# Softplus of a selective scan: from VectorE to ScalarE and GpSimd

**Profile.** One profiled execution on the slowest core, in us unless ns is written; L12 is line 12 of the kernel. 1 busy time (PEld: TensorE's weight loads), 2 busy tenths in 40 slices (PEclk: granted clock), 3 DMA queues, 4 the chain that ended last, 5 costly groups with the idle time before them and its releaser, 6 DMA issues.

```text
span 5866.3 us, 54013 instructions
## 1 busy us (share of the span) xinstructions
PE 4076.3 (69%) x13272; PEld 1950.5 (33%) x13272; DVE 4714.0 (80%) x3981; ACT 3541.7 (60%) x3840; POOL 3867.1 (66%) x2948
## 2 busy tenths in 40 slices
PE   6856666668785666666868566666677866666667
PEld 4422322234442222322444222232244422222234
DVE  4489999994448999999444999999944499999984
ACT  4477777752447777775244777777524477777752
POOL 2089999980208999998020899999702089999970
PEclk9889898989797989899989798989998979898998
DMA  0021122210002122121000222222100022121110
GB/s 22 7 68 63 66 65 62 68 49 8 7 7 67 63 68 65 62 68 49 8 7 9 68 65 65 65 63 67 46 8 7 15 64 65 62 68 64 64 46 6
DMA packets 106450, 273.67 MB, mean 47 GB/s; under 512 B 21188, under 2 KB 21188, under 8 KB 104996
## 3 DMA queue, kind: packets, MB, share of 16 engines
q1 hardware_dynamic: 105668, 266.43, 14.5%
q10 hardware_dynamic: 448, 3.54, 0.2%
HBM read 263.99 MB, written 5.90 MB: 46 GB/s over the span
## 4 chain that ended last, share of the span: by engine, by line
DVE 32%; issue 30%; PE 26%; ACT 6%; POOL 4%; DVEq 1%; DMA 0%; ACTq 0%; POOLq 0%; SPq 0%
PE psum L730 13%; DVE work L1172 12%; DVE psum L1158 8%; PE psum L893 4%; PE psum L854 3%; DVE work L1119 3%; POOL work L445 2%; DVE work L1134 2%; ACT work L651 2%; PE psum L809 2%; PE psum L778 1%; PE psum L875 1%; DVE work L1182 1%; ACT work L642 1%; POOL work L464 1%
## 5 line engine op out<-in xcount | busy, mean ns | idle before, releaser
L445 POOL TENSOR_TENSOR work<-work 128x768 f32<-128x768 f32 x1152 | 2150.6, 1872 | 54.4 <-ACT work L651 54.4
L893 PE MATMUL psum<-work,packed_weights 128*128 128x512 f32 (+1 forms) x4608 | 1931.3, 547 | 94.1 <-DVE work L1143 46.9
L875 PE MATMUL psum<-b_c_split_rows,state_selectors 96*128 96x512 bf16 x3312 | 903.1, 358 | 1315.5 <-DVE work L1172 1266.5
L642 ACT ACTIVATE work<-work,neg_a 128x768 f32<-128x768 f32 x1152 | 1025.0, 929 | 1012.2 <-PE psum L893 1009.1
L1172 DVE TENSOR_TENSOR_SCAN work<-work,small,psum 128x768 f32<-128x768 f32 x768 | 1387.8, 1807 | 41.8
L464 POOL TENSOR_TENSOR work<-work,c_rows_spread 128x768 f32<-128x768 f32 x648 | 1176.4, 1815 | 115.3 <-DVE work L1172 111.8
L893 PEld LDWEIGHTS psum<-work,packed_weights 128*128 128x128 f32 x4608 | 886.2, 214 | 934.7 <-issue 821.7
L1158 DVE TENSOR_TENSOR psum<-work,psum 128x768 f32<-128x768 f32 x1152 | 1082.6, 940 | 37.8 <-POOL work L445 34.4
L651 ACT ACTIVATE work<-work,small,neg_a 128x768 f32<-128x768 f32 x1152 | 1076.8, 1015 | 7.6 <-DVE work L1134 2.6
L875 PEld LDWEIGHTS psum<-b_c_split_rows,state_selectors 96*128 96x128 bf16 x3312 | 222.4, 102 | 1942.8 <-DVE work L1172 1709.1
L1172 DVE TENSOR_TENSOR_SCAN work<-work,psum 128x768 f32<-128x768 f32 x384 | 671.0, 1747 | 14.6 <-ACT work L642 8.9
(11 more groups left out here) (137 smaller groups left out, 4077.3 us busy)
## 6 DMA issues: line engine op xcount, KB each, us to landing
c_rows_spread<-c_rows SPq DMA_DIRECT2D x1296, 192.0 KB, 3.3
scan_input<-in_x SPq DMA_DIRECT2D x4, 864.0 KB, 6.4
out<-work ACTq DMA_DIRECT2D x4, 864.0 KB, 4.8
work<-in_xpw SPq DMA_DIRECT2D x4, 648.0 KB, 4.0
c_rows<-dt_and_c_rows SPq DMA_DIRECT2D x8, 288.0 KB, 2.7
packed_weights<-in_pack SPq DMA_DIRECT2D x1, 979.5 KB
b_c_split_rows<-in_masks SPq DMA_DIRECT2D x4, 236.2 KB
back_weights<-in_back SPq DMA_DIRECT2D x1, 600.0 KB
```

What stands on the lines that cost most here:

```text
L445: nc.gpsimd.tensor_tensor(ring(G, t), ring(G, t), u(UX[r % 2], PC), ALU.mult)\
L642: f(ring(A, t), u(DL[r % 2], PC), ACT.Exp, scale=NA[:, k:k + 1]).then_inc(a_ready.sem, 1)
L875: last = mm(PS[:, bank + c0 // 512, 0:cw], spread, PBC[:, 2 * s + which, at + c0:at + c0 + cw], start=True, stop=True)
L893: last = mm(PS[:, Y_BANK + c0 // 512, 0:cw], ident, ring(A, t)[:, c0:c0 + cw], start=(n == 0), stop=(n == NSTATE - 1), skip_group_check=True)
```

**Timings so far.**

- median of 3 runs: 5875.87 us (5866.28 to 5877.02)
- profiled execution: 5868.37 us, span 5866.3 us
- granted TensorE clock, mean: 0.89
- VectorE busy: 4714.0 us, 80%
- TensorE busy: 4076.3 us, 69%
- GpSimd busy: 3867.1 us, 66%
- ScalarE busy: 3541.7 us, 60%

**Computes.**

```python
dlt = jnp.einsum('bkrl,kdr->bkdl', dlt, dt_proj_w) + dt_proj_b[None, :, :, None]
dlt = jax.nn.softplus(dlt)
dA = dlt[..., None] * A_log[None, :, :, None, :]
phi = jnp.exp(-jnp.cumsum(dA, axis=3))
dbx = dlt[..., None] * jnp.swapaxes(b, 2, 3)[:, :, None] * xs[..., None]
h = phi * jnp.cumsum(dbx / (phi + 1e-12), axis=3)
y = jnp.einsum('bkdln,bknl->bkdl', h, c) + Ds[None, :, :, None]
```

**Change tried.** VectorE's two operations of softplus go. ScalarE takes |z| and relu(z), both from PSUM with the bias added, in place of z and then |z|. GpSimd makes the minimum from a difference, a Relu of ScalarE and a second difference (cubic - relu(cubic - ln - margin)), and then adds relu(z). Two of GpSimd's products with C go to VectorE, so the shares are 7 and 9. The places of the parts within a run are moved.

```diff
-BY_POOL = (1, 3, 4, 6, 8, 10, 11, 13, 15)
-BY_DVE = (0, 2, 5, 7, 9, 12, 14)
+BY_POOL = (1, 3, 6, 9, 11, 13, 14)
+BY_DVE = (0, 2, 4, 5, 7, 8, 10, 12, 15)
-DT_AT, DT_USED = 9, 12
-CUBIC_AT, LOG1P_AT, DLT_AT, CUMSUM_AT, UX_AT = 5, 5, 6, 7, 13
+DT_AT, DT_USED = 10, 12
+CUBIC_AT, OVER_AT, LOG1P_AT, DLT_AT, CUMSUM_AT, UX_AT = 4, 5, 8, 9, 7, 12
...
+                def over(r):
+
+                    pool.wait_ge(sp_ln.sem, sp_ln.at(b, r + 1))
+                    pool.wait_ge(sp_cubic.sem, sp_cubic.at(b, r + 1))
+                    nc.gpsimd.tensor_tensor(u(TL, PC), u(TW, PC), u(TL, PC), ALU.subtract).then_inc(sp_over.sem, 1)
+
+                def log1p(r):
+
+                    pool.wait_ge(sp_margin.sem, sp_margin.at(b, r + 1))
+                    nc.gpsimd.tensor_tensor(u(TL, PC), u(TW, PC), u(TL, PC), ALU.subtract).then_inc(sp_log1p.sem, 1)
+
+                def dlt(r):
+
+                    pool.wait_ge(dt_sb.sem, dt_sb.at(b, r + 1))
+                    pool.wait_ge(sp_log1p.sem, sp_log1p.at(b, r + 1))
+                    nc.gpsimd.tensor_tensor(u(DL[r % 2], PC), u(DL[r % 2], PC), u(TL, PC), ALU.add)\
+                        .then_inc(dlt_ready.sem, 1)
...
+                    if r + 1 < RUNS and n == OVER_AT:
+                        over(r + 1)
+                    if r + 1 < RUNS and n == LOG1P_AT:
+                        log1p(r + 1)
+                    if r + 1 < RUNS and n == DLT_AT:
+                        dlt(r + 1)
...
-                    f(u(DL[r % 2], PC), two_banks(C_BANK), ACT.Identity, bias=one("dtb", 128, r // 3))\
-                        .then_inc(dt_sb.sem, 1)
-
-                def softplus_abs(r):
-                    act.wait_ge(dt_sb.sem, dt_sb.at(b, r + 1))
-                    if r >= 2:
                         act.wait_ge(cs_ready.sem, cs_ready.at(b, r))
                         act.wait_ge(g_ready.sem, g_ready.at(b, (r - 1) * NSTATE))
-                    f(u(CS[r % 2], PC), u(DL[r % 2], PC), ACT.Abs).then_inc(sp_abs.sem, 1)
+                    f(u(CS[r % 2], PC), two_banks(C_BANK), ACT.Abs, bias=one("dtb", 128, r // 3)).then_inc(sp_abs.sem, 1)
+                    f(u(DL[r % 2], PC), two_banks(C_BANK), ACT.Relu, bias=one("dtb", 128, r // 3))\
+                        .then_inc(dt_sb.sem, 1)
...
+                def softplus_margin(r):
+                    act.wait_ge(sp_over.sem, sp_over.at(b, r + 1))
+                    f(u(TL, PC), u(TL, PC), ACT.Relu, bias=small(MARGIN, 128)).then_inc(sp_margin.sem, 1)
...
+                            if ahead and block_no == 3 and part == decay:
+                                softplus_margin(r + 1)
...
-                def log1p(r):
-                    dve.wait_ge(sp_cubic.sem, sp_cubic.at(b, r + 1))
-                    dve.wait_ge(sp_ln.sem, sp_ln.at(b, r + 1))
-                    v.scalar_tensor_tensor(out=u(TL, PC), in0=u(TL, PC), scalar=LOG_MARGIN, in1=u(TW, PC),
-                                           op0=ALU.add, op1=ALU.min).then_inc(sp_log1p.sem, 1)
-
-                def dlt(r):
-                    dve.wait_ge(sp_log1p.sem, sp_log1p.at(b, r + 1))
-                    v.scalar_tensor_tensor(out=u(DL[r % 2], PC), in0=u(DL[r % 2], PC), scalar=0.0, in1=u(TL, PC),
-                                           op0=ALU.max, op1=ALU.add).then_inc(dlt_ready.sem, 1)
```

More of the change, by code:

```diff
@@ L204, in build @@
         CT = 104
-        EPS5, ONE, CUBB, CUBC, LEAST = 120, 121, 122, 123, 124
+        EPS5, ONE, CUBB, CUBC, LEAST, MARGIN = 120, 121, 122, 123, 124, 125
         XG, XN, XL, SQ, NR, DD = (k * L for k in range(6))
@@ L281, in build @@
             ("split_lo", 8), ("dt_rows_ready", 4)))
-        dt_psum, dt_sb, sp_abs, sp_exp, sp_square, sp_ln, sp_quad, sp_cubic, sp_log1p, dlt_ready, cs_ready, \
+        dt_psum, dt_sb, sp_abs, sp_exp, sp_square, sp_ln, sp_over, sp_margin, sp_quad, sp_cubic, sp_log1p, dlt_ready, cs_ready, \
             ux_ready = (sig(n, p) for n, p in (
-                ("dt_psum", RUNS), ("dt_raw", RUNS), ("softplus_abs", RUNS), ("softplus_exp", RUNS),
-                ("softplus_square", RUNS), ("softplus_ln", RUNS), ("softplus_quadratic", RUNS),
+                ("dt_psum", RUNS), ("dt_relu", RUNS), ("softplus_abs", RUNS), ("softplus_exp", RUNS),
+                ("softplus_square", RUNS), ("softplus_ln", RUNS), ("softplus_over", RUNS), ("softplus_margin", RUNS), ("softplus_quadratic", RUNS),
                 ("softplus_cubic", RUNS), ("softplus_log1p", RUNS), ("dlt", RUNS), ("dlt_cumsum", RUNS),
@@ L467, in _ @@
                 cubic(0)
+                over(0)
+                log1p(0)
+                dlt(0)
                 dlt_x(0)
@@ L589, in softplus_square @@
                     if r >= 1:
-                        act.wait_ge(dlt_ready.sem, dlt_ready.at(b, r))
+                        act.wait_ge(sp_log1p.sem, sp_log1p.at(b, r))
                     f(u(TW, PC), u(CS[r % 2], PC), ACT.Square, bias=small(CUBB, 128), scale=CUB_SCALE)\
@@ L597, in softplus_ln @@
                     act.wait_ge(sp_exp.sem, sp_exp.at(b, r + 1))
+                    if r >= 1:
+                        act.wait_ge(dlt_ready.sem, dlt_ready.at(b, r))
                     f(u(TL, PC), u(CS[r % 2], PC), ACT.Ln, bias=small(ONE, 128)).then_inc(sp_ln.sem, 1)
+                def softplus_margin(r):
+                    act.wait_ge(sp_over.sem, sp_over.at(b, r + 1))
+                    f(u(TL, PC), u(TL, PC), ACT.Relu, bias=small(MARGIN, 128)).then_inc(sp_margin.sem, 1)
                 for j in range(9):
@@ L623, in _ @@
                     if j == 3:
-                        softplus_abs(0)
                         softplus_exp(0)
@@ L629, in _ @@
                         softplus_ln(0)
+                    if j == 6:
+                        softplus_margin(0)
                 act.wait_ge(lo_ready.sem, lo_ready.at(b))
@@ L665, in _ @@
                                     raw_dt(r + 1)
-                                softplus_abs(r + 1)
                             if ahead and block_no == 1 and part == decay:
@@ L961, in _ @@
             v.memset(small(ONE, 128), 1.0)
+            v.memset(small(MARGIN, 128), -LOG_MARGIN)
             v.memset(small(CUBB, 128), -0.75 * CUB_SCALE)
@@ L1147, in y_run @@
                             .then_inc(y_out.sem, 1)
-                log1p(0)
-                dlt(0)
                 cumsum(0)
@@ L1182, in _ @@
                             v.tensor_tensor(ak, gk, two_banks(C_BANK), ALU.mult).then_inc(ch_dve.sem, 1)
[L1183 to L1186, removed]
                         if r + 1 < RUNS and n == CUMSUM_AT:
```

**Estimate beforehand.** GpSimd was taken to bind at 52.6 us a run; with waits a run was put at about 53.2 us against 55, 130 us less in all over 72 runs: 5740 us, 5640 to 5840 in 8 of 10 cases.

**After the run.** The edit cost 0.99% of the run time.

The kernel after takes 5927.35 us, median of 4 runs (5920.98 to 5952.87), against 5876.39 us: a ratio of 1.0099, 95% interval 1.0066 to 1.0132. It is slower by 51 us, or 1%. The ratios of the experiments are taken to further executions of the kernel before that were made beside each of them, with medians of 5884.11 us (the first four experiments) and 5879.13 us (the last two); they differ from the plain quotients of the medians by up to 0.1%. The profiled execution was the longest of the four, 5952.87 us, span 5950.8 us. Lines of the kernel after have other numbers: L1155 is VectorE's running sum of dlt (L1134 before), L1191 the scan of a piece, L1177 the product with B, L1201 VectorE's product with C, L463 and L488 GpSimd's products with dlt*x and with C, L434, L439 and L445 its three new operations, L482 the copy of a carry.

A forecast was written before the change was run, and what follows sets the result against it.

The forecast's parts named there:

- 4.87 us a run leave VectorE: In the scan, one call of each softplus line leaves VectorE in every run: 2.76 + 2.11 = 4.87 us.
- 51.6 us a run: VectorE alone in the scan would go from 55 to about 51.6 us a run.
- The price of 0.74 us: Each product with C moved to VectorE costs 0.74 us (3.38 less 2.64 us a step), two together 1.48 us a run.
- GpSimd becomes the engine that binds, at 52.6 us a run: GpSimd loses two products, gains three operations, one more at 1.82 us: from 50.8 to 52.6 us, the shortest possible run.
- The share of 92.3%: GpSimd's busy share in the scan before, 184.61 of 200 us, taken of a 55 us run as 50.8 us.
- The late Ln: At the difference, behind piece n = 5, GpSimd would wait some 2 to 3 us for ScalarE's Ln if it kept its lead.
- The other side of the prediction: Late Ln and later sum each hold their engine 2 us a run, GpSimd reaches 56 us: about 5950 us; slower 0.08.
- its 53.2 us: Expected length of a run of the scan: about 53.2 us, after taking back about a quarter of the 173 us gain.

The follow-up runs named there:

- the first four experiments: Sum's second input in PSUM, kernel after (5740.2 us) and before (5869.14); difference one piece later, kernel after (5959.57); new product shares alone, kernel before (5875.04).
- the last two: Kernel after with GpSimd waiting for the running sum (5748.8 us); kernel after with the sum's second input in PSUM and the difference one piece later (5672.73 us).

**Why the prediction was wrong.**

It said 5740 us, faster by 136 us; measured were 5927.35 us, slower by 51 us. The mechanism that it left out is a wait of VectorE for GpSimd inside an instruction: the operation's recorded duration is longer than its shortest call, though the profile shows no wait. That surplus is called a hold here. A run is one pass through 16 states, and there are 72 of them.

**The main cause.** VectorE's running sum of dlt, which the change doesn't touch, grew from 1.99 to 4.61 us a call: it now waits for GpSimd to finish dlt and begins as GpSimd enters a row of large operations without a break. With the sum's second input taken from PSUM, the sum took 1.79 us and the kernel 5740 us; with the sum untouched and a pause of about 2 us of GpSimd beside it, it took 1.80 us and the kernel 5749 us. These two edits take away the same conflict, each from its own side, and give nearly the same time, 3% below the change as it was made. So the growth of the sum took about 180 us, more than the whole gain that the change had otherwise.

**The step that failed: 4.87 us a run leave VectorE.** The prediction took the mean durations of the two lines of softplus (2.76 and 2.11 us), subtracted them, and added two products, to come to 51.6 us a run. But the shortest calls of these lines took 0.95 and 0.96 us. Of the 4.87 us some 1.9 were work and 3 were a hold, and here the hold did not leave with the instructions that showed it: as much came back on the running sum, for whose growth the prediction's sum had no term. Per run, runs 2 to 16 of the first image (the waits: those that the profile names, 360 to 1240 us):

| us a run | before | after |
|---|---|---|
| the two lines of softplus, work | 1.9 | 0 |
| their holds | 2.8 | 0 |
| hold of the running sum (duration less 1.76) | 0.20 | 2.85 |
| VectorE's waits | 0.06 | 0.69 |
| products with C, at 0.74 each | 5.2 | 6.7 |

The column before sums to 10.2 us and so does that after: 1.9 us of work and 2.8 us of hold went, 2.65 us of hold, 0.63 us of waits and 1.48 us of products came. That gives +0.1 us; measured was +0.34 (55.60 to 55.94), and the rest is not accounted for. The holds alone were 3.0 before and 2.85 after: what left the two lines came back on the next instruction that has two inputs in SBUF.

**The products.** The price of 0.74 us was right as a difference of steps, both before and after. Yet with nothing but the two products moved to VectorE, and softplus left there, the kernel took 5875 us, the same within 0.4%: the first line of softplus fell from 2.76 to 1.26 us when GpSimd had two products fewer. A price read from steps doesn't include what a change does to the holds.

**GpSimd becomes the engine that binds, at 52.6 us a run.** Wrong as well. With the sum's input in PSUM and GpSimd's wait for the Ln removed, a run took 52.4 us; VectorE waited about 0.1 us in it and GpSimd 1.7 us, and GpSimd was busy for 50.7 us (851.77 of 880 us). VectorE still binds. The share of 92.3% that the prediction used is that of 200 us; from 360 to 1240 us GpSimd was busy for 800.54 of 880 us, 91.0%. It also included stretches in which GpSimd was itself held: in the kernel before, a copy of one column whose median is 0.18 us took up to 1.71 us, and a product with dlt*x, 1.82 us in the median, up to 2.55 us.

**The late Ln.** The prediction said that GpSimd, at its first new operation (the difference), would wait for ScalarE's Ln for 2 to 3 us; it waited 1.45 us. It also took this to be on the path. With the difference placed one piece later that wait went, and the kernel was no faster (5960 us), for the sum grew from 4.61 to 6.27 us a call and GpSimd waited for VectorE elsewhere, 2.8 us a run. The wait for the Ln had been some 15 us ahead of the sum, so it did not itself let the sum in; that the sum met GpSimd's row at another point is the likely reason, and it is not shown. Only with the sum freed did the same edit bring some 60 us (5740 to 5673, of which a few us may lie between the two sets of executions).

**The other side of the prediction** was "about 5950 us", near to what came, but by a late Ln and a late sum that each hold their engine for 2 us. Its own addition is off: 52.6 and twice 2 us are 56.6, not 56, which would be near 5990 us. The sum came late by 0.6 us and the Ln by 1.45; the rest was the hold, so that the number came near is luck.

The number that the prediction gave is also the time that the kernel takes when the hold is removed (5740 us). In part that has a reason: the prediction let all holds go with the two lines and came to 51.6 us a run for VectorE alone, and VectorE without the hold was busy for 51.8 us (857.97 of 880, times 53.16). But its 53.2 us were GpSimd's 52.6 and some waits, and GpSimd was busy there for only 50.9 us; that the total agrees is luck.

The Trainium skill, "SBUF — State Buffer", section "Who interferes with whom", says that a VectorE instruction with two SBUF inputs contends with a GpSimd instruction that reads SBUF, as its second input comes through the read interface that the two share. It also says there that a VectorE instruction with at most one SBUF input doesn't contend, unless it runs in one of the modes that use both ports. This case agrees: the sum took 4.61 us with two inputs in SBUF and 1.79 us with one of them in PSUM, and the scans of the pieces and the products, which take one of their two large inputs from PSUM, kept their 1.81 and 0.94 us throughout. The same page, section "SBUF: two separate sides", says that the one that starts first holds the shared ports for its whole instruction while the other blocks. By that a wait would end with the GpSimd instruction under way, at most 1.8 us later. Here the traces differ: in the kernel after the sum stood through two products of GpSimd (5.24 us in all) and twice through five operations (10.4 us), with the difference one piece later through four and the end of a fifth (9.08 us), and in the kernel before a call of the first softplus line stood for 6.50 us.

What stays open: which break lets VectorE in. The longest calls (6.50, 9.08 and 10.4 us) ended only after GpSimd had run out of work, by about the shortest duration of the operation itself. But the sum was let in beside a copy of one column in most runs and, in each third run of the kernel after, behind one product (3.35 us); the two calls of 10.4 us came in such places, with operations of the same names around them. The traces don't say what decides.

**What to carry to other kernels.**

Before an operation is priced, compare its mean with its shortest call: where they differ and nothing shows as a wait, the surplus may be a hold that falls to another instruction, and only the shortest call should be counted on as saved by removing the operation. Where GpSimd runs without breaks, a VectorE operation that reads two tensors from SBUF can stand behind several of GpSimd's (five here, 10.4 us). Two remedies worked here: one of its inputs in PSUM, or a wait of GpSimd for it, which cost 0.3 us a run against the other (53.42 against 53.16 us). And an edit that closes a wait of one engine can lengthen a hold of another, as the sum's 4.61 to 6.27 us here: time it again after each such edit.

**What the runs showed of the hardware that was not expected.**

- An operation of 0.95 us lasted up to 6.55 us, and a sum of 1.76 us up to 10.4 us, while all waits of VectorE that the profile names came to 0.7 us a run in the kernel after. The hold is counted as busy time: VectorE was "busy" for 97.7% of the stretch from 800 to 1000 us after.
- The conflict acts on both sides: GpSimd's copy of one column took 1.69 us in place of 0.18 us beside the last part of a sum.
- Two whole products (1.8 us each) of GpSimd went ahead of a sum that had been started 0.03 us before the first of them by the record, and in two of 72 calls four whole operations and most of a fifth.
